# A product-key feed-forward stage: row loads issued by ScalarE, and a new order of work on TensorE and VectorE

### What is the reference?

```python
def _L0_ffn_ref(hidden_states, Wq, keys, down_embed, up_embed, Wg, Wu, Wd):
    ...
    q = hidden_states @ Wq.T
    ...
    sim = jnp.einsum('pbthn,hkpn->pbthk', q, keys)
    sx, ix = jax.lax.top_k(sim[0], TOPK)
    sy, iy = jax.lax.top_k(sim[1], TOPK)
    all_scores = (sx[..., :, None] + sy[..., None, :]).reshape(b, t, HEADS, TOPK * TOPK)
    all_indices = (ix[..., :, None] * NUM_KEYS + iy[..., None, :]).reshape(b, t, HEADS, TOPK * TOPK)
    scores, pk = jax.lax.top_k(all_scores, TOPK)
    indices = jnp.take_along_axis(all_indices, pk, axis=-1)
    down = down_embed[indices]
    up = up_embed[indices]
    w = jnp.einsum('btd,bthkd->bthk', hidden_states, down)
    w = jax.nn.silu(w) * jax.nn.softmax(scores, axis=-1)
    experts_states = jnp.einsum('bthk,bthkd->btd', w, up)
    mlp = jax.nn.silu(hidden_states @ Wg.T) * (hidden_states @ Wu.T) @ Wd.T
    return mlp + experts_states
...
x = x + _L0_xattn_ref(_layernorm(x, axis=-1), ctx_1024, ...)
x = x + _L0_ffn_ref(_layernorm(x, axis=-1), ...)
x = x + _L1_xattn_ref(ctx_1024, ctx_1024, _layernorm(x, axis=-1), ...)
x = x + _L1_ffn_ref(_layernorm(x, axis=-1), ...)
return x
```

### What was edited?

The eight row loads of a tile are issued by ScalarE, ahead of the tile's last silu, into three row buffers instead of two; ScalarE also clears these buffers. SyncE's order becomes first key store, row store, second key store, key load. On TensorE `mix_out` is cut into four parts laid between the feeds, three quarters of `weigh` come first, and `sims` goes to the end of the tile. On VectorE all four mixes come first, `keys` is cut in two (`marks`, `thresholds`) with `trim` between, and `clip` goes ahead. In both attentions the last round's scores and their maxima go behind the turning and its copy. The buffer `xnT` lives only in the first attention.

```diff
@@ -284,10 +284,13 @@
                 scores(n, bank)
         for n in range(TILES + 1):
             for r in range(R):
-                if n + AHEAD < TILES:
+                ahead = n + AHEAD < TILES
+                if ahead and r < R - 1:
                     scores(n + AHEAD, r)
                 if n < TILES:
                     turn(n, r)
+                if ahead and r == R - 1:
+                    scores(n + AHEAD, r)
                 if n:
                     values(n - 1, r)
 
@@ -357,6 +361,8 @@
                     norm.vector_keep_lo(dve, n - LEFT, turn_bank[:, 3 * P:4 * P])
                 if r != ACT_ROUND:
                     keep_round(dve, nc.vector.tensor_copy, n, r)
+                if ahead and r == R - 1:
+                    tops(n + AHEAD, r)
                 if r == 0:
                     if n >= 2:
                         norm.vector_moments(dve, n - 2)
@@ -556,12 +562,13 @@
                 nc.vector.tensor_copy(value[:, 4 * D * t:4 * D * t + 4 * D], banks[t % NB][:, :]).then_inc(dve_turned, 1)
 
 
-def dense_attention(nc, io, x, stats, xnT, ident, ctxT, early, splits, next_norm):
+def dense_attention(nc, io, x, stats, ident, ctxT, early, splits, next_norm):
 
     with ExitStack() as keep:
         mk = Memory(nc, keep, "a0")
...
@@ -779,40 +787,36 @@
         DOWNS, GATES, UPS = 8, 2, 2
         SILUS, FEEDS = DOWNS + GATES, DOWNS + GATES + UPS
         SELECT_LINKS, ROW_LINKS, CLIP_LINKS = 5, 3, 2
-        LOADS = 1 + TOKENS_AT_ONCE
+        OUT_CHUNKS = E_CHUNKS + INTER // P
         block = stack.enter_context(nc.Block())
 
         @block.sync
         def _(sp):
-            sp.wait_ge(zeroed, 1)
             for n in range(TILES):
 
-                keys, by_turn = slot_keys[n].rearrange("p (h c k) -> p h c k", h=SIM_HEADS, c=SLOTS_H), slot_rows[n].rearrange(
-                    "(q t) (s a) -> t s q a", t=TOKENS_AT_ONCE, a=ROWS)
+                keys = slot_keys[n].rearrange("p (h c k) -> p h c k", h=SIM_HEADS, c=SLOTS_H)
+                sp.wait_ge(marks_made, n + 1)
+                sp.dma_start(keys[:, :, 2:4, :], key_out[:, n % 2, :, 2:4, :]).then_inc(keys_stored, 16)
                 sp.wait_ge(rows_made, n + 1)
                 sp.dma_start(slot_rows[n], row_out[:, n % 2, :, :, :].rearrange("p h c a -> p (h c a)")).then_inc(rows_stored, 16)
-                sp.wait_ge(marks_made, n + 1)
-                sp.dma_start(keys[:, :, 2:4, :], key_out[:, n % 2, :, 2:4, :]).then_inc(keys_stored, 16)
-                sp.wait_ge(rows_stored, 16 * (n + 1))
-                if n >= 2:
-
-                    sp.wait_ge(weight_ready, QUARTERS * (n - 1))
-                for t in range(TOKENS_AT_ONCE):
-                    sp.dma_start(row_in[SLOTS * t:SLOTS * t + SLOTS, n % 2, :, t, :], by_turn[t]).then_inc(slots_loaded[n % 2], 16)
                 sp.wait_ge(keys_made, n + 1)
                 sp.dma_start(keys[:, :, 0:2, :], key_out[:, n % 2, :, 0:2, :]).then_inc(keys_stored, 16)
+                if n >= 2:
+
+                    sp.wait_ge(weight_ready, QUARTERS * (n - 1))
                 sp.wait_ge(keys_stored, 32 * (n + 1))
                 sp.dma_start(key_in[:, n % 2, :, :],
-                             slot_keys[n].rearrange("(q t) (s k) -> (t s) q k", t=TOKENS_AT_ONCE, k=SUBKEYS)).then_inc(slots_loaded[n % 2], 16)
+                             slot_keys[n].rearrange("(q t) (s k) -> (t s) q k", t=TOKENS_AT_ONCE, k=SUBKEYS)).then_inc(keys_loaded[n % 2], 16)
 
         @block.tensor
         def _(pe):
-            def sims(n):
-                if n:
+            def sims(n, banks=(0, 1)):
+                if n and banks[0] == 0:
                     pe.wait_ge(shifted_ready, n)
-                for bank in range(2):
+                for bank in banks:
                     last = split_matmul(matmul, sim_bank[bank][:, :], [t[:, P * n:P * n + P] for t in xn], (splits.sim_hi[:, bank, :], splits.sim_lo[:, bank, :]))
-                last.then_inc(sims_ready, 1)
+                if banks[-1] == 1:
+                    last.then_inc(sims_ready, 1)
 
             def feed(pair, step):
 
...
@@ -843,7 +847,8 @@
             def weigh(n, quarter):
                 turn = QUARTERS * n + quarter
                 if quarter == 0:
-                    pe.wait_ge(slots_loaded[n % 2], 16 * LOADS * (n // 2 + 1))
+                    pe.wait_ge(keys_loaded[n % 2], 16 * (n // 2 + 1))
+                    pe.wait_ge(rows_loaded[n % ROW_SETS], 16 * TOKENS_AT_ONCE * (n // ROW_SETS + 1))
                 if turn >= WEIGHTS:
 
...
-            def mix_out(n):
-                pe.wait_ge(mixed_ready, QUARTERS * (n + 1))
-                pe.wait_ge(hidden_ready, (n // 2 + 1) * UPS)
-                if n:
-
-                    pe.wait_ge(out_added, n)
-                if n >= LEFT:
-                    next_norm.tensor_turn(pe, n - LEFT, out_bank[:, D:D + P])
-                for c in range(E_CHUNKS):
-                    nc.tensor.matmul(out_bank[:, 0:D], mixed[:, n % 2, c, :], up[:, c, :], start=(c == 0), stop=False)
-                for c in range(INTER // P):
-                    last = nc.tensor.matmul(out_bank[:, 0:D], hidden[:, n // 2 % 2, c, P * (n % 2):P * (n % 2) + P], wdT[:, c, :],
-                                            start=False, stop=(c == INTER // P - 1))
-                last.then_inc(out_ready, 1)
+            def mix_out(n, first, end):
+                if first == 0:
+                    pe.wait_ge(mixed_ready, QUARTERS * (n + 1))
+                    pe.wait_ge(hidden_ready, (n // 2 + 1) * UPS)
+                    if n == 0:
+                        pe.wait_ge(last_turned, 1)
+                    else:
+
+                        pe.wait_ge(out_added, n)
+                    if n >= LEFT:
+                        next_norm.tensor_turn(pe, n - LEFT, out_bank[:, D:D + P])
+                for c in range(first, end):
+                    if c < E_CHUNKS:
+                        last = nc.tensor.matmul(out_bank[:, 0:D], mixed[:, n % 2, c, :], up[:, c, :], start=(c == 0), stop=False)
+                    else:
+                        i = c - E_CHUNKS
+                        last = nc.tensor.matmul(out_bank[:, 0:D], hidden[:, n // 2 % 2, i, P * (n % 2):P * (n % 2) + P], wdT[:, i, :],
+                                                start=False, stop=(c == OUT_CHUNKS - 1))
+                if end == OUT_CHUNKS:
+                    last.then_inc(out_ready, 1)
 
             early.wait(pe, "ffn")
             pe.wait_ge(splits.ready, len(splits.parts))
             sims(0)
-            last_products(0, TILES - LEFT)
-            feeds(0, range(0, 4))
+            feeds(0, range(0, 6))
             sims(1)
             for t in range(TILES - LEFT, TILES):
                 at = P * (t - TILES + LEFT)
                 norm.tensor_turn(pe, t, weight_bank[0][:, at:at + P])
-            feeds(0, range(4, FEEDS))
+            feeds(0, range(6, FEEDS))
+            last_products(0, TILES - LEFT)
             sims(2)
             pe.wait_ge(norm.kept, 1)
             last_products(TILES - LEFT, TILES)
-            pe.wait_ge(last_turned, 1)
+            parts = [(5 * i, 5 * i + 5) for i in range(4)]
             for n in range(TILES):
-                even, pair = n % 2 == 0, n // 2 + 1
-                first, second_ = ((0, 1, 2), (3, 4, 5)) if even else ((6, 7, 8), (9, 10, 11))
-                weigh(n, 0)
-                weigh(n, 1)
+                steps = [(n // 2 + 1, range(6 * (n % 2) + i, 6 * (n % 2) + i + 1)) for i in range(6)]
+                for quarter in range(3):
+                    weigh(n, quarter)
                 if n:
-                    mix_out(n - 1)
-                weigh(n, 2)
-                if n + LEAD + 1 < TILES:
-                    sims(n + LEAD + 1)
-                feeds(pair, first)
+                    mix_out(n - 1, *parts[0])
+                feeds(*steps[0])
                 weigh(n, 3)
-                feeds(pair, second_)
-            mix_out(TILES - 1)
+                for i in range(1, 4):
+                    if n:
+                        mix_out(n - 1, *parts[i])
+                    feeds(*steps[i])
+                for bank in range(2):
+                    if n + LEAD + 1 < TILES:
+                        sims(n + LEAD + 1, (bank,))
+                    feeds(*steps[4 + bank])
+            for part in parts:
+                mix_out(TILES - 1, *part)
 
         @block.scalar
         def _(act):
@@ -927,22 +942,42 @@
                     for step in steps:
                         silu(pair, step)
 
+            def load_rows(n):
+                by_turn = slot_rows[n].rearrange("(q t) (s a) -> t s q a", t=TOKENS_AT_ONCE, a=ROWS)
+                if n >= ROW_SETS:
+
+                    act.wait_ge(weight_ready, QUARTERS * (n - ROW_SETS + 1))
+                act.wait_ge(rows_stored, 16 * (n + 1))
+                for t in range(TOKENS_AT_ONCE):
```

(94 more changed lines are left out.)

### What did one profiled run look like?

One profiled execution on the slowest core, in us unless ns is written; L12 is line 12 of the kernel. 1 busy time (PEld: TensorE's weight loads), 2 busy tenths in 40 slices (PEclk: granted clock), 3 DMA queues, 4 the chain that ended last, 5 costly groups with the idle time before them and its releaser, 6 DMA issues. The chain is left out here.

```text
span 856.1 us, 13950 instructions
## 1 busy us (share of the span) xinstructions
PE 776.2 (91%) x4632; PEld 654.9 (77%) x4632; DVE 698.6 (82%) x1852; ACT 444.8 (52%) x1055; POOL 243.0 (28%) x323
## 2 busy tenths in 40 slices
PE   6989998699999999988789998739999999999997
PEld 4757778588998999987557877637888888888886
DVE  3688885887889889893558987377999999999997
ACT  4697751444344344330478774225665555556564
POOL 3169764212132132320215676301010111101010
PEclk9999998899999999989899999769999999999999
DMA  8100000456556565552000000117766667676662
GB/s 258 42 35 1 2 1 1 142 142 167 141 156 174 142 166 156 170 148 76 0 1 1 2 2 1 38 31 157 170 142 150 155 139 166 134 166 143 151 147 69
DMA packets 79320, 87.40 MB, mean 102 GB/s; under 512 B 38800, under 2 KB 65168, under 8 KB 74768
## 3 DMA queue, kind: packets, MB, share of 16 engines
q1 hardware_dynamic: 78960, 85.82, 39.8%
q10 hardware_dynamic: 288, 0.68, 0.2%
HBM read 66.04 MB, written 20.45 MB: 101 GB/s over the span
## 5 line engine op out<-in xcount | busy, mean ns | idle before, releaser
L1348 ACT ACTIVATE f1e_gate<-f1e_g 128x512 f32<-128x512 f32 x132 | 78.9, 598 | 102.1 <-PE f1e_g L1278 101.5
L1402 DVE TENSOR_TENSOR f1e_hid_lo<-f1e_hid,f1e_hid_hi 128x512 fp32r<-128x512 f32 x132 | 104.1, 789 | 0.1
L1269 POOL TENSOR_TENSOR f1e_w_lo<-f1e_raw,f1e_w_hi 128x384 fp32r<-128x384 f32 x31 | 32.6, 1051 | 251.0 <-ACT f1e_w_hi L1338 251.0
L1388 DVE TENSOR_TENSOR f1e_scaled<-f1e_gate,f1e_comb 128x512 f32<-128x512 f32 x128 | 88.9, 694 | 5.8 <-DMA f1e_comb<-comb_rows 4.6
L1398 DVE TENSOR_TENSOR f1e_hid<-f1e_scaled,f1e_u 128x512 f32<-128x512 f32 x128 | 88.0, 687 | 4.4
L855 PE MATMUL f0t_weight<-f0t_row_in,f0t_key_in 128*128 128x128 f32 x512 | 70.1, 289 | 21.7 <-DMA f0t_key_in<-slot_keys 13.8
L1355 ACT ACTIVATE f1e_hid_hi<-f1e_hid 128x512 fp32r<-128x512 f32 x132 | 82.6, 626 | 10.7 <-DVE f1e_hid L1398 10.4
L855 PEld LDWEIGHTS f0t_weight<-f0t_row_in,f0t_key_in 128*128 128x128 f32 x512 | 64.8, 202 | 24.6 <-DMA f0t_key_in<-slot_keys 16.7
L1072 DVE TENSOR_TENSOR f0t_mixed<-f0t_act_w,f0t_weight 128x512 f32<-128x512 f32 x64 | 42.5, 681 | 36.9 <-PE f0t_weight L855 36.7
L923 ACT ACTIVATE f0t_act_w<-f0t_feed 128x512 f32<-128x512 f32 x64 | 38.3, 599 | 63.3 <-PE f0t_feed L188 60.6
L304 ACT ACTIVATE a0t_exps<-a0t_scores,a0t_neg_top 128x77 f32<-128x77 f32 x256 | 58.7, 376 | 16.3 <-DVE a0t_neg_top L326 16.2
(11 more groups left out here) (263 smaller groups left out, 2062.5 us busy)
## 6 DMA issues: line engine op xcount, KB each, us to landing
f1e_comb<-comb_rows SPq DMA_DIRECT2D x64, 512.0 KB, 6.3
slot_keys<-f0t_key_out SPq DMA_DIRECT2D x32, 512.0 KB, 3.2
f1e_raw<-in_pairs SPq DMA_DIRECT2D x32, 192.0 KB, 6.4
slot_rows<-f0t_row_out SPq DMA_DIRECT2D x16, 128.0 KB, 2.3
f0t_row_in<-slot_rows SPq DMA_DIRECT2D x128, 16.0 KB, 2.2
main_x<-in_x SPq DMA_DIRECT2D x1, 1024.0 KB, 7.9
early_up<-in_up SPq DMA_DIRECT2D x1, 1024.0 KB, 6.0
a0t_raw_downT<-in_downT SPq DMA_DIRECT2D x1, 1024.0 KB, 6.5
```

The lines of the kernel that those rows point to most:

```text
L1348: nc.scalar.activation(gate[:, n % 2, :], g_bank[n % 2][:, :], ACT.Silu).then_inc(silu_ready, 1)
L1388: nc.vector.tensor_tensor(scaled[:, n % 2, :], gate[:, n % 2, :], comb[:, pair % 2, 512 * g:512 * g + 512], ALU.mult).then_inc(scaled_read ...
L1402: nc.vector.tensor_tensor(hid_lo[:, n % RING, :], hid[:, n % RING, :], hid_hi[:, n % RING, :].bitcast(F32), ALU.subtract).then_inc(lo_read ...
```

### What were the times without the change?

| what | value |
|---|---|
| time, median of 3 runs | 858.59 us (856.27 to 858.9) |
| profiled execution, its own time | 857.88 us |
| its span in the trace | 856.1 us |
| TensorE (PE) busy | 776.2 us, 91% |
| VectorE (DVE) busy | 698.6 us, 82% |
| ScalarE (ACT) busy | 444.8 us, 52% |
| GpSimd (POOL) busy | 243.0 us, 28% |
| product-key part in the trace | about 150 to 410 us |

### What was expected?

The prediction took TensorE to bound the middle of the product-key stage. Its terms, +33 (stall) - 10 - 5 (keys) + 4 (start) - 3 (attentions) = +19 us, gave 878 us, range 856 to 893.

### Did it help?

Slower: a run takes 5.9% more time than it did.

The changed kernel takes 911.05 us (median of 4 runs, 905.83 to 911.63) against 858.75 us before (4 runs): a ratio of 1.059, 95% interval 1.055 to 1.063. It is slower by 5.9%. The profiled execution took 911.63 us, its span is 909.8 us.

The account below looks back on a forecast made before the run.

Parts of the forecast that it names:

- The main cause: Odd tiles of the product-key stage: row loads ahead of ScalarE's last silu delay the bank TensorE's last feed needs; 33 us.
- The size of the stall: TensorE's last feed in seven odd tiles: starts at 18 us instead of 13.5, 4.5 to 5 us each, 33 us.
- rows ready at 11 us: VectorE in the product-key stage: rows of tile n+2 finished 11 us into a tile, before about 13.
- "Room" in the even tiles: Even tiles of the product-key stage: the delayed silu is needed only by the next tile's second feed, with room.
- The start: First tiles: perhaps 4 us lost to ScalarE's buffer clearing, tile 2's tops behind first mixes, tile 1's loads awaiting silus.
- The key load's gain: TensorE's key waits in the product-key stage: at most 10 us saved in the middle and 5 at the end.
- The attentions: Reordering in the attentions: put at minus 3 us.
- TensorE's work in a tile: Middle of the product-key stage: some 14.2 us of TensorE work in a tile of about 15.

### Why the prediction had the right cause and too small a loss

**The main cause, as forecast.** The forecast was 878 us, the measured time 911.05 us. The eight row loads of a tile stand in ScalarE's order ahead of a silu. In odd tiles that silu empties the bank that TensorE's last feed needs, so TensorE stands still until ScalarE has waited for the stored rows and issued eight loads. This wait took 48.0 us in the trace, seven times 6.9 us. Moving the last silu of each tile ahead of the loads, with nothing else changed, brought the time from 911.05 to 867.39 us; doing so in odd tiles alone gave 870.63 us (one run); taking the loads off ScalarE and back to SyncE gave 856.02 us. The new order of TensorE and VectorE is the same in all of these, so it is not what makes the kernel slower.

**The size of the stall was too small.** The prediction put it at 4.5 to 5 us, 33 us in all, against 48.0 us measured. It counted from a tile's start: rows ready at 11 us, 2.1 us from there to the first load, 4.2 us of issuing and a silu of 0.6 us, while TensorE comes to its last feed at 13.5 us. The term that failed most is the first. In the odd tile that starts at 263.67 us in the trace, the rows are ready after 15.0 us (278.64), and in the seven odd tiles after 12.4 to 16.0 us, 14.3 on the mean. Of the 4 us that were missing in this tile, 1.8 are a wait for the exponential: VectorE's `select`, the step that picks the experts, could start only at 272.48. The rest does not hang on the loads: with them on SyncE, where `select` waited for nothing, the rows still took 13.1 us (273.80 to 286.88). The issuing took 4.98 us in this tile, 4.3 to 5.3 us over the tiles. TensorE in turn came later than put, after 15.65 us, or the stall would have been longer still: the feed started after 22.82 us, 7.17 us of waiting.

**"Room" in the even tiles was wrong for another reason.** The prediction saw room there, because it looked only for the feed that needs the delayed silu. But the next instruction behind that silu in ScalarE's order is the exponential that begins its work on the next tile, and `select`, the rows and their store hang on it. So the loads of one tile delay the rows of the next: loads until 269.76, silu until 270.41, a table load (ACT_TABLE_LOAD) of 1.28 us, exponential until 272.45, `select` at 272.48 us. What is left when all last silus stand ahead of the loads shows the price: 867.39 us against 856.02 us with the loads on SyncE. `select` waited 12.9 us for the exponential in the one and 4.4 us in the other. TensorE's 17.4 us of waits for other silus are only in part the loads' doing: 10.2 us of them, in two waits at the start, are there with the loads on SyncE too.

**The clock was left out.** In the 8 us around the stall TensorE was busy 0.92 us. After it the granted clock was 0.55 on the mean for 6.6 us, close to the lower of its two levels (1.2 of 2.4 GHz), although TensorE was then busy 6.51 us of them, and 1.00 after that; 24 weight matmuls took 4.95 instead of 2.84 us. Over the part the same matmuls were busy 258.2 us at a mean clock of 0.88: 11.6 us longer than before (246.6 at 0.96) and 13.7 us longer than in the same order with the loads on SyncE (244.5 at 0.94). A stall that comes again in every second tile is paid for twice.

**The start was put at 4 us and cost more.** From tile 0 to tile 4 the changed kernel takes 83.1 us, before it took 59.5. Of the difference 13.0 us are two of the stalls above (6.46 us in tile 1, 6.52 us in tile 3). Of the other 10.6 us, 5.3 are a wait in tile 0 for silus behind the late exponential of tile 2, the cost that the prediction named when it said that tile 2's `tops` move behind the first mixes; it is there with the loads on SyncE too. The loads of tiles 1 and 2, issued for 4.75 and 4.52 us between the silus of tile 0, also make tile 1 wait 3.4 us for its rows. The rest holds the lower clock. With the loads issued by SyncE those four tiles take 61.5 us.

**The key load's gain came, and was outweighed.** TensorE's wait for the key load, 13.8 us before, is gone from the changed kernel; the prediction had put it at 15 us. Part of it may be owed to the stalls, which give the keys more time (argued, not shown): with the last silu ahead of the loads 4.5 us are left, with the loads on SyncE 5.3 us, both in the last tile. The attentions were put at minus 3 us: the product-key part began at 136.2 to 139.1 us in the traces of five kernels with the new order and at 139.6 us before, and what follows it took 441.9 us instead of 445.2. The attentions' order was not run by itself, and the start differs by 2.9 us between kernels that are alike up to there, so this gain is not shown.

**The sum, in the traces.** The forecast was +33 for the stall, -15 for the keys, +4 for the start and -3 for the attentions. The product-key part grew by 60.3 us: 48.0 for the stall, 17.4 of other waits for silus, 11.6 of longer busy time, less 13.8 for the keys and less 4.5 at the first weight products (7.9 us of waiting before, 3.4 after), 58.7 us in all. The prediction had put the busy time at nothing. The other parts took 6.6 us less. TensorE's work in a tile, put at 14.2 us by the prediction, was 14.4 us before (144.0 us in ten tiles); the forecast's sum does not use it.

The Trainium skill's page "Perfetto Trace Analysis", section "DMA Instruction — HWDGE (DVE, Sync)", says that the issuing sequencer is free for its next instruction only once the descriptors are all generated. By that rule the silu starts where the issuing ends, and the trace agrees: the loads end at 285.79 and the silu starts at 285.84 us.

The Trainium skill's page "DMA: Bandwidth & Descriptors", section "Issuing engines are not separate DMA queues", says that issuing on several engines at once saves only the sequencer's time to start a transfer, usually small beside the transfer. For one load the trace agrees: of 16 KB, it took 472 ns to issue and landed 2.7 us after its issue (medians). But eight, one behind the other, took 4.98 us, longer than one takes to land, with a silu behind them. So the sequencer's time was the cost, and moving it moved the cost.

### What carries over to other kernels?

Issuing small loads takes the issuing engine's time like any instruction, here about 0.6 us for each of eight (4.98 us in all); before moving them to another engine, list what stands behind them in that engine's order, and who waits for it, the first instruction of the next round included. Put them where the engine would wait anyway: behind the second key store SyncE had to wait anyway. With the same issuing there the key load came 1.9 us later after that store, but TensorE did not wait for it in the middle of the stage. A wait that recurs can take the clock with it, as it did here (0.88 instead of 0.96 over the part), so count the work behind the stall at its slower rate. And work out when an input is ready from the whole order of the engine that makes it: here the rows came 14.3 us into an odd tile on the mean, not 11.

### What did the runs show of the hardware?

The issuing cost is nearly the same on both engines: the median load took 472 ns to issue on ScalarE and 448 ns on SyncE, where the loads were moved back, with single ones up to 1.4 us on either; eight took 4.3 to 5.3 us on ScalarE and 3.8 to 5.6 us on SyncE. And the low clock came with a delay: in the stretch of idling it was 0.73 on the mean, in the busy 6.6 us after it 0.55.
